# Pair products laid out through a scratch in DRAM instead of copies and DMAs within SBUF

## The chip, the cores and the metric

The kernel runs on one core of a Trainium2 chip. The time is device microseconds for one execution; lower is better. Five engines run their own instruction streams and meet at semaphores: PE (matrix multiply), ACT, DVE, POOL and SP. SP and POOL issue the DMAs here.

## The reference

26 embedding rows per sample are looked up; with the dense input they make 27 vectors of 128 values for each of 2048 samples. The 351 products of pairs of these vectors, and the dense input again, go through three layers.

```
e = jnp.stack([tbl_0[ids[:, 0]], tbl_1[ids[:, 1]], ...], axis=1)
combined = jnp.concatenate([sparse_x, dense_x[:, None, :]], axis=1)
interact = jnp.einsum('bfd,bgd->bfg', combined, combined)
z = interact[:, _TRIU_I, _TRIU_J]
h = jnp.concatenate([z, r_dense_x], axis=1)
h = jnp.maximum(h @ W_top1 + b_top1, 0.0)
h = jnp.maximum(h @ W_top2 + b_top2, 0.0)
y = h @ W_top3
```

## The kernel before

The 2048 samples go in 16 tiles of 128, numbered 0 to 15 here; four tiles make a chunk (`c`, with `k` its tile), two tiles a half (`h`). Every engine walks through the same list of steps for a tile (`STEPS`, line 87): even tiles have one list, odd tiles another, the last two tiles a third and fourth, and `FINAL_STEPS` comes after all tiles. There is no scheduler; each engine does its part of a step in the order of the list and waits on semaphores.

Rows of 20 tables are gathered by POOL (line 499, 20 indirect DMAs for a tile, into two buffers that alternate). In steps T0 to T4 PE transposes four of them at a time into one PSUM bank, `turn_ps` (line 527), and ACT copies them to `xt` (line 700); the bank is single, so T1 on PE waits for ACT's copy of T0, and so on. The 6 small tables are not gathered: in steps L0 to L11 DVE builds masks of ids (line 820, one step pair ahead), PE multiplies table and masks (line 543) and ACT copies the result (line 712). The ids for the masks come by DMA: SP loads those of one table for one half at a time into three slots of `ids_b` (line 337), three lookups ahead (`next_ids`, line 339). In the even tile of each of the halves in the middle SP makes four such loads; the first of them is for the mask that DVE builds in step L4, and PE needs that mask in L6, behind G0.

In steps G0 to G3 PE makes the pair products of 8 groups of four samples (line 567), and ACT and DVE copy them to `gram` (line 675): partition f, free dimensions second vector and sample. The first layer wants them as rows of a contraction dimension, `pairs`, three tiles of 128 partitions: for each second vector j the products with the j vectors before it, on j partitions (`places`, line 106). Vectors 26 to 15 (`COPIED`) are laid out by copies of ACT and DVE, two by each in each of the steps C0, C1, C2 of the next even tile (line 380). Vectors 14 to 1 (`BY_DMA`) go by 14 DMAs from SBUF to SBUF (line 370), which SP issues in threes between the loads of ids. In the next odd tile steps S0 to S2 split `pairs` into two parts, `z_hi` and `z_lo` (lines 743 and 806), and steps E0 to E6 are the three layers (lines 575 to 607), whose scores SP stores (line 400). For the last half nothing comes after to hide this: the copies, then S and E stand in `FINAL_STEPS`, and POOL, which has no more to gather, issues 5 of the 14 DMAs.

Of the kernel before, what the change touches and what calls it, by code (L numbers as in the profile page):

```python
# [23 lines left out]
F32 = mybir.dt.float32  # L24
# [5 lines left out]
P = 128  # L30
# [35 lines left out]

COPIED = list(range(NF, NF - KZ * Q, -1))
COPY_STEPS = 3
BY_DMA = list(range(NF - KZ * Q, 0, -1))

LAST_POOL = BY_DMA[::3]
LAST_SP = [j for j in BY_DMA if j not in LAST_POOL]
IDS = 3
# [13 lines left out]
STEPS = [  # L87
    "T0 L0 C0 T1 L1 C1 T2 L2 C2 T3 L3 T4 L4 S3 L5 G0 L6 G1 L7 G2 G3".split(),
    "T0 L0 T1 L1 T2 L2 T3 T4 L3 S0 S1 S2 G0 G1 E0 E1 E2 E3 G2 E4 E5 G3 E6".split(),
]  # L90

LAST_STEPS = [
    "T0 T1 T2 T3 T4 C0 G0 C1 G1 C2 G2 S3 G3".split(),
    "T0 S0 S1 S2 T1 E0 T2 E1 T3 E2 E3 T4 G0 G1 G2 G3".split(),
]

FINAL_STEPS = "C0 C1 C2 F4 F5 F6 S3 S0 S1 S2 E0 E1 E2 E3 E4 E5 E6".split()

# [7 lines left out]
def places():  # L106

    place = {j: (i // Q, i % Q * QUAD) for i, j in enumerate(COPIED)}
    room = {j: QUAD - j for j in COPIED}
    for j in BY_DMA:  # L110
        best = min((j0 for j0 in room if room[j0] >= j), key=lambda j0: room[j0])
        t, z = place[best]
        place[j] = (t, z + QUAD - room[best])
        room[best] -= j
    return place
# [37 lines left out]
def tile_steps(c, k):  # L153

    halves = lookup_halves(c, k)
    for name in (LAST_STEPS if in_last(c) and k >= HALF else STEPS)[k % HALF]:
        kind, n = name[0], int(name[1:])
        if kind == "L":
            if halves:
                yield kind, *halves[n]  # L160
        elif in_first(c) and (kind in "CSE" and k < HALF or kind == "T" and k == 0):
            continue
        else:
            yield kind, n, 0
# [19 lines left out]
def build(nc, dense_t, ids, ids_t, tables, w1z, w1, b1, w2, b2, w3, y):  # L184
    with ExitStack() as ctx:
# [44 lines left out]
        w2_in = weights_in[:, K1 * H1:K1 * H1 + N1 * H2]  # L230

        turn_ps = psum("turn_ps", [P, TURN * P])
        look_ps = psum("look_ps", [P, TURN * P])
# [34 lines left out]
        s_pairs = [sem(f"s_pairs{b}") for b in range(2)]  # L268
        s_copied = {name: sem(f"s_copied_{name}") for name in ("act", "dve")}
        s_pairs_pool = sem("s_pairs_pool")  # L270
# [88 lines left out]

        def pairs_of(h, j):  # L360

            t, z = PLACE[j]
            p0 = gram_row(h, (j - 1) // GG)
            return pairs[z:z + j, t, :], gram[p0:p0 + j, (j - 1) % GG, :]

        def lay_out_pairs(eng, h, js, done):

            for j in js:
                place, products = pairs_of(h, j)
                eng.dma_start(place, products).then_inc(done, 16)  # L370

        def copy_pairs(name, eng, copy, c, h, n):

            if n == 0:
                half_in_gram(eng, c, h)
                if not (in_first(c) and h == 0):

                    eng.wait_ge(s_split, splits(c, h, K1 - SPLITS))
            for j in COPIED[(0 if name == "act" else 1)::2][n::COPY_STEPS]:
                last = copy(*pairs_of(h, j))  # L380
            last.then_inc(s_copied[name], 1)

        def copies(c, h):

            return c * (2 * COPY_STEPS) + (h + 1) * COPY_STEPS

        def open_pairs(eng, c, h):

            half_in_gram(eng, c, h)
            if not (in_first(c) and h == 0):  # L390

                eng.wait_ge(s_split, splits(c, h, K1 - SPLITS))
                eng.sem_inc(s_load_open, 1)

# [7 lines left out]
        def pairs_laid_out(eng, c, h):  # L402

            if in_last(c) and h == 1:
                eng.wait_ge(s_pairs[h], c * (len(BY_DMA) * 16) + len(LAST_SP) * 16)
                eng.wait_ge(s_pairs_pool, len(LAST_POOL) * 16)
            else:
                eng.wait_ge(s_pairs[h], (c + 1) * (len(BY_DMA) * 16))
            for name in s_copied:
                eng.wait_ge(s_copied[name], copies(c, h))  # L410

# [3 lines left out]
        def _(sp):  # L415
# [26 lines left out]
            def chunk(c):  # L442
                for k in range(TILES):
                    pairs_now = k % HALF == 0 and not (in_first(c) and k == 0)
                    if pairs_now:
                        before = half_before(c, k)
                        open_pairs(sp, *before)

                    loads = [v + IDS for v, e in lookup_halves(c, k) if e == 0 and not (in_last(c) and v + IDS >= NL)]
                    for at in range(0, len(BY_DMA), PAIRS_STEP):  # L450
                        if pairs_now:
                            lay_out_pairs(sp, before[1], BY_DMA[at:at + PAIRS_STEP], s_pairs[before[1]])
                        if loads:
# [18 lines left out]
            chunk(CHUNKS - 1)  # L472

            open_pairs(sp, CHUNKS - 1, 1)
            lay_out_pairs(sp, 1, LAST_SP, s_pairs[1])
# [179 lines left out]
        def take_round(eng, copy, c, k, i, quads, done):  # L655
# [7 lines left out]
            if k % HALF == 0 and i == 0 and not in_first(c):  # L663

                eng.wait_ge(s_pairs[k // HALF], c * (len(BY_DMA) * 16))
                for name in s_copied:
                    eng.wait_ge(s_copied[name], copies(c, k // HALF) - 2 * COPY_STEPS)

# [11 lines left out]
        def _(act):  # L680
# [83 lines left out]
            def chunk(c):  # L764
                for k in range(TILES):
                    for kind, n, e in tile_steps(c, k):
                        if kind == "T":
                            take_batch(c, k, n)
                        elif kind == "L" and e == 1:
                            take_lookup(c, n)  # L770
                        elif kind == "C":
                            copy_pairs("act", act, nc.scalar.copy, *half_before(c, k), n)
# [11 lines left out]
            for kind, n, h in final_steps():  # L784
                if kind == "C":
                    copy_pairs("act", act, nc.scalar.copy, CHUNKS - 1, h, n)
                elif kind == "S":
                    upper_part(CHUNKS - 1, h, n)
# [4 lines left out]
        def _(dve):  # L793
# [88 lines left out]
            def chunk(c):  # L882
                for k in range(TILES):
                    for kind, n, e in tile_steps(c, k):
                        if kind == "L":
                            v1, e1 = divmod(2 * n + e + 2, 2)
                            if not (in_last(c) and v1 >= NL):
                                mask(c, v1, e1)
                        elif kind == "C":
                            copy_pairs("dve", dve, nc.vector.tensor_copy, *half_before(c, k), n)  # L890
                        elif kind == "S":
# [10 lines left out]
            for kind, n, h in final_steps():  # L902
                if kind == "C":
                    copy_pairs("dve", dve, nc.vector.tensor_copy, CHUNKS - 1, h, n)
                elif kind == "S":
                    split_input(CHUNKS - 1, h, n)
# [33 lines left out]
```

## Time and profile before

| | |
|---|---|
| time, median of 3 runs | 465.94 us (465.53 to 466.49) |
| profiled execution, span | 463.8 us |
| PE busy | 368.4 us, 79% |
| ACT busy | 304.3 us, 66% |
| POOL busy | 314.4 us, 68% |
| DVE busy | 235.7 us, 51% |
| mean granted clock of PE | 0.926 |
| DMA, mean over the span | 74 GB/s |

The span goes from the first to the last instruction of the profiled execution; the median is 2.18 us above it. Busy shares are means over a start of about 60 us (tables, weights), fourteen tiles in steady state at about 25 us each, and an end of some 25 us after the last products. A row of a timeline gives the start and the length in us, the engine, the line of the code, the operation, the number of instructions, and in brackets how long the engine had stood idle and what it had waited for.

### The profile page before, as it was taken

To read this page: it belongs to the slowest core of one execution; us is meant where nothing else is said; L and a number is where in the kernel's file an instruction comes from. 1 tells how busy PE (TensorE), PEld (TensorE's weight loads), DVE (VectorE), ACT (ScalarE), POOL (GpSimd) and SP (SyncE) were. 2 spreads that over 40 slices of the span, in tenths; PEclk is the share of its full clock that TensorE was granted. 3 is DMA by queue.
4 is the path that set the end of the run, shared out by engine and by line. 5 is a ranking of instruction groups with operands and counts; after the bars stand their busy time and mean duration, and the time that the engine had idled before them with its cause. 6 is when DMAs were issued, how large, how long until landed. Compare 5 with 4: busy or idle time off the path is not lost.

```text
span 463.8 us, 8403 instructions
## 1 busy us (share of the span) xinstructions
PE 368.4 (79%) x2752; PEld 343.2 (74%) x2752; DVE 235.7 (51%) x694; ACT 304.3 (66%) x674; POOL 314.4 (68%) x333
## 2 busy tenths in 40 slices
PE   0526578979889888979798978898897979687947
PEld 0526478869788888969697878787896969587836
DVE  2528665348553765357453854385536734143332
ACT  1424518697875786687667787678659776776732
POOL 6778777577777777777777777777777777760020
PEclk9987859899899898999899999999899999888969
DMA  6993223123222342134212432133213321220000
GB/s 133 235 239 82 68 67 93 46 65 100 74 65 53 89 98 63 52 76 105 71 52 55 105 76 63 51 95 89 63 51 86 79 51 53 60 52 1 1 10 2
DMA packets 24795, 34.44 MB, mean 74 GB/s; under 512 B 10262, under 2 KB 18638, under 8 KB 24764
## 3 DMA queue, kind: packets, MB, share of 16 engines
q0 software_dynamic: 10400, 21.03, 19.0%
q1 hardware_dynamic: 14364, 13.02, 10.4%
q8 instruction: 17, 0.28, 0.3%
q14 instruction: 14, 0.11, 0.1%
HBM read 33.15 MB, written 0.01 MB: 72 GB/s over the span
## 4 chain that ended last, share of the span: by engine, by line
PE 51%; ACT 32%; SPq 7%; issue 5%; DVE 3%; DMA 2%; ACTq 0%; DVEq 0%
PE gram_ps L567 18%; ACT gram L675 17%; PE look_ps L543 15%; ACT xt L700 10%; PE turn_ps L527 6%; PE shared_ps L575 4%; PE shared_ps L576 4%; PE shared_ps L577 4%; ACT pairs L380 2%; SPq L419 1%; DMA ids_b<-in_ids_t 1%; SPq L438 1%; SPq L436 1%; SPq L370 1%; DVE masks L820 1%
## 5 line engine op out<-in xcount | busy, mean ns | idle before, releaser
L499 POOL DMA_INDIRECT rows<-in_tbl,idx x320 | 310.9, 972 | 102.5 <-issue 101.6
L820 DVE TENSOR_SCALAR masks<-ids_b,row_no 125x256 fp32r<-125x256 int32 x400 | 125.2, 376 | 86.8 <-PE look_ps L543 73.2
L675 ACT COPY gram<-gram_ps 26x104 f32<-26x104 f32 x384 | 128.3, 334 | 41.9 <-PE gram_ps L567 37.3
L543 PE MATMUL look_ps<-masks,table_hi 125*128 125x256 f32 x400 | 120.0, 328 | 36.7 <-DVE table_lo L806 26.2
L567 PE MATMUL gram_ps<-xt 128*128 128x104 f32 x1024 | 125.0, 278 | 4.2 <-ACT xt L700 2.6
L567 PEld LDWEIGHTS gram_ps<-xt 128*128 128x128 f32 x1024 | 121.0, 196 | 6.9 <-ACT xt L700 3.3
L543 PEld LDWEIGHTS look_ps<-masks,table_hi 125*128 125x128 f32 x400 | 85.9, 215 | 40.3 <-issue 25.0
L543 PE MATMUL look_ps<-masks,table_lo 125*128 125x256 f32 x400 | 111.4, 306 | 0.0
L700 ACT COPY xt<-turn_ps 128x512 f32<-128x512 f32 (+1 forms) x92 | 81.2, 921 | 27.8 <-PE turn_ps L527 26.6
L543 PEld LDWEIGHTS look_ps<-masks,table_lo 125*128 125x128 f32 x400 | 86.7, 217 | 0.0
L527 PE MATMUL turn_ps<-ident,rows 128*128 128x128 f32 x304 | 53.5, 303 | 41.1 <-ACT xt L700 41.1
L675 DVE COPY gram<-gram_ps 26x104 f32<-26x104 f32 x128 | 44.2, 345 | 68.8 <-PE gram_ps L567 67.6
L527 PEld LDWEIGHTS turn_ps<-ident,rows 128*128 128x128 f32 x304 | 36.4, 153 | 53.6 <-ACT xt L700 47.8
L712 ACT COPY xt<-look_ps 128x256 f32<-128x256 f32 x48 | 29.5, 615 | 36.8 <-PE look_ps L543 35.7
L575 PE MATMUL shared_ps<-z_hi,w_hi 128*128 128x256 f32 x128 | 39.9, 312 | 7.5 <-DVE z_lo L806 7.0
L576 PE MATMUL shared_ps<-z_lo,w_hi 128*128 128x256 f32 x128 | 37.9, 296 | 0.0
L577 PE MATMUL shared_ps<-z_hi,w_lo 128*128 128x256 f32 x128 | 37.7, 295 | 0.0
L575 PEld LDWEIGHTS shared_ps<-z_hi,w_hi 128*128 128x128 f32 x128 | 26.2, 205 | 10.0 <-DVE z_lo L806 7.5
L756 ACT ACTIVATE whole<-shared_ps,b1s 128x256 f32<-128x256 f32 x32 | 15.2, 473 | 23.8 <-PE shared_ps L577 23.4
L855 DVE CAST h_hi<-whole 128x256 fp32r<-128x256 f32 x32 | 10.3, 321 | 33.2 <-ACT whole L756 33.2
L576 PEld LDWEIGHTS shared_ps<-z_lo,w_hi 128*128 128x128 f32 x128 | 26.4, 206 | 0.0
L577 PEld LDWEIGHTS shared_ps<-z_hi,w_lo 128*128 128x128 f32 x128 | 26.3, 205 | 0.0
(40 smaller groups left out, 227.8 us busy)
## 6 DMA issues: line engine op xcount, KB each, us to landing
ids_b<-in_ids_t SPq DMA_DIRECT2D x48, 125.0 KB
rows<-in_tbl,idx POOLq DMA_INDIRECT x320, 2.5
xt<-in_tbl SPq DMA_DIRECT2D x5, 448.0 KB
dense_x<-in_dense_t SPq DMA_DIRECT2D x8, 128.0 KB, 2.5
gram<-in_w1z SPq DMA_DIRECT2D x1, 768.0 KB, 16.4
xt<-in_tbl SPq DMA_DIRECT2D x1, 560.0 KB
gram<-in_W_top SPq DMA_DIRECT2D x1, 512.0 KB, 18.0
xt<-in_tbl SPq DMA_DIRECT2D x5, 52.0 KB
```

The source lines that it names most:

```text
L499: pool.indirect_dma_start(rows[:, k % 2, slot, :], None, tables[f], bass.IndirectOffsetOnAxis(ap=idx[:, k, f:f + 1], axis=0),).then_inc(s_ ...
L527: last = nc.tensor.transpose(turn_bank(c, k, i)[:, j * P:(j + 1) * P], rows[:, k % 2, ROWS.index(f), :], ident[:])
L543: last = nc.tensor.matmul(look_ps[:, 0:HS], (table_hi, table_lo)[part][:, table_at[f] + e * PART[f] + k, :], masks[:, e, k, :], start=firs ...
L567: last = nc.tensor.matmul(gram_ps[:, r % 2, j, 0:Q * NF], xt[:, k, grp * Q:(grp + 1) * Q, :].rearrange("p q f -> p (q f)"), xt[:, k, grp * ...
L575: nc.tensor.matmul(out, w_hi, x_hi, start=start, stop=False)
L576: nc.tensor.matmul(out, w_hi, x_lo, start=False, stop=False)
L577: return nc.tensor.matmul(out, w_lo, x_hi, start=False, stop=stop)
L675: last = copy(gram[to:to + NF, :, samples].rearrange("p g s -> p s g"), gram_ps[p0:p0 + NF, r % 2, :, at:at + GG])
L700: last = nc.scalar.copy(xt[:, k, :, f:f + (n - 1) * step + 1:step].rearrange("p s f -> p f s"), turn_bank(c, k, i)[:, at * P:(at + n) * P] ...
L712: nc.scalar.copy(xt[:, k:k + HALF, :, LF[v % NL]], look_ps[:, 0:HS].rearrange("p (k s) -> p k s", k=HALF)).then_inc(s_look_taken, 1)
L756: last = nc.scalar.activation(whole[:, u % 2, :], shared_ps[:, b, 0:HS], ACT.Relu, bias=b1s[:, u:u + 1])
L820: last = nc.vector.tensor_scalar(masks[:, e, k, :], ids_b[:, slot, :], row_no[:, row_kind[LOOKED[f]], at:at + 1], None, ALU.is_equal)
```

## The change

`gram` is written as before. SP then stores the half's products to a scratch in DRAM, `products`, by two DMAs (`put_aside`), waits until both have landed (`open_pairs`), and loads them back by nine DMAs (`lay_out_pairs`). Each of the nine brings a band of up to three second vectors as three side by side blocks: 26, 23, 20, ... 2 partitions, 3 KB a row. All copies of ACT and DVE into `pairs`, the steps C0 to C2 and their semaphores are gone. SP issues three bands, then a load of ids, and so on; the fourth load comes after the last band. For the last half SP issues bands 26, 20, 14, 8, 2 and POOL 23, 17, 11, 5. `gram` can be written again once the store has landed.

```
-    "T0 L0 C0 T1 L1 C1 T2 L2 C2 T3 L3 T4 L4 S3 L5 G0 L6 G1 L7 G2 G3".split(),
+    "T0 L0 T1 L1 T2 L2 T3 L3 T4 L4 S3 L5 G0 L6 G1 L7 G2 G3".split(),
...
-    "T0 T1 T2 T3 T4 C0 G0 C1 G1 C2 G2 S3 G3".split(),
+    "T0 T1 T2 T3 T4 G0 G1 G2 S3 G3".split(),
...
-FINAL_STEPS = "C0 C1 C2 F4 F5 F6 S3 S0 S1 S2 E0 E1 E2 E3 E4 E5 E6".split()
+FINAL_STEPS = "F4 F5 F6 S3 S0 S1 S2 E0 E1 E2 E3 E4 E5 E6".split()
...
+        def put_aside(sp, c, h):
+
+            half_in_gram(sp, c, h)
+            if not in_first(c):
+                sp.wait_ge(s_pairs[h], c * (len(BANDS) * 16))
+            sp.sem_inc(s_load_open, 1)
+            for half_j in range(2):
+                p0 = gram_row(h, half_j)
+                sp.dma_start(products[h, :, half_j * GG:(half_j + 1) * GG, :],
+                             gram[p0:p0 + NF, :, :]).then_inc(s_aside[h], 16)
...
+        def lay_out_pairs(eng, h, tops, done):
+
+            for top in tops:
+                z = PLACE[top][1]
+                n = min(KZ, top)
+                eng.dma_start(pairs[z:z + top, KZ - n:KZ, :], products[h, 0:top, top - n:top, :]).then_inc(done, 16)
...
         def open_pairs(eng, c, h):
 
-            half_in_gram(eng, c, h)
+            eng.wait_ge(s_aside[h], (c + 1) * 32)
             if not (in_first(c) and h == 0):
 
                 eng.wait_ge(s_split, splits(c, h, K1 - SPLITS))
-                eng.sem_inc(s_load_open, 1)
+            eng.sem_inc(s_load_open, 1)
...
                     if pairs_now:
                         before = half_before(c, k)
+                        put_aside(sp, *before)
                         open_pairs(sp, *before)
...
-                    for at in range(0, len(BY_DMA), PAIRS_STEP):
+                    for at in range(0, len(BANDS), PAIRS_STEP):
                         if pairs_now:
-                            lay_out_pairs(sp, before[1], BY_DMA[at:at + PAIRS_STEP], s_pairs[before[1]])
+                            lay_out_pairs(sp, before[1], BANDS[at:at + PAIRS_STEP], s_pairs[before[1]])
                         if loads:
                             next_ids(sp, c, loads.pop(0))
+                    for v in loads:
+                        next_ids(sp, c, v)
```

SP's instructions at the start of an even tile in the loop, before: three DMAs within SBUF, then the first load of ids (`s_mask1` tells that its slot is free).

```order
L392 ISA [waits s_gram_act0,s_gram_dve0,s_gram_act1,s_gram_dve1]
L370 DMA pairs<-gram 14x256 [waits s_split]
L370 DMA pairs<-gram 13x256
L370 DMA pairs<-gram 12x256
L341 ISA
L337 ISA [waits s_mask1]
L337 DMA ids_b<-in_ids_t 125x256
```

The same place after:

```order
L361 REGISTER_ALU [waits s_gram_act0,s_gram_dve0,s_gram_act1,s_gram_dve1]
L365 DMA products<-gram 26x3328 [waits s_pairs1]
L365 DMA products<-gram 26x3328
L377 REGISTER_ALU
L380 ISA [waits s_aside1]
L373 DMA pairs<-products 26x768 [waits s_split]
L373 DMA pairs<-products 23x768
L373 DMA pairs<-products 20x768
L338 ISA
L334 ISA [waits s_mask1]
L334 DMA ids_b<-in_ids_t 125x256
```

In front of the load of ids there now stand two stores, the wait for their landing (`s_aside1`) and three bands.

ACT's instructions in the same even tile, before: its copies from `turn_ps` (steps T0 to T3) with the copies into `pairs` between them.

```order
L700 COPY xt<-turn_ps 128x4x128 [waits s_turned0]
L711 ISA
L712 COPY xt<-look_ps 128x256 [waits s_look]
L380 COPY pairs<-gram 24x256
L380 COPY pairs<-gram 18x256
L692 REGISTER_ALU
L700 COPY xt<-turn_ps 128x4x128 [waits s_turned0]
L380 COPY pairs<-gram 22x256
L380 COPY pairs<-gram 16x256
L692 REGISTER_ALU
L700 COPY xt<-turn_ps 128x4x128 [waits s_turned0]
```

The same place after:

```order
L688 COPY xt<-turn_ps 128x4x128 [waits s_turned0]
L699 ISA
L700 COPY xt<-look_ps 128x256 [waits s_look]
L680 REGISTER_ALU
L688 COPY xt<-turn_ps 128x4x128 [waits s_turned0]
L680 REGISTER_ALU
L688 COPY xt<-turn_ps 128x4x128 [waits s_turned0]
```

Nothing stands between ACT's copies of the transposes any more but the copy of a lookup.

SP's last DMAs, for the last half, before:

```order
L370 DMA pairs<-gram 13x256 [waits s_gram_act0,s_gram_dve0,s_gram_act1,s_gram_dve1,s_split]
L370 DMA pairs<-gram 12x256
L370 DMA pairs<-gram 10x256
L370 DMA pairs<-gram 9x256
L370 DMA pairs<-gram 7x256
L370 DMA pairs<-gram 6x256
L370 DMA pairs<-gram 4x256
L370 DMA pairs<-gram 3x256
L370 DMA pairs<-gram 1x16x16
```

and after:

```order
L365 DMA products<-gram 26x3328 [waits s_gram_act0,s_gram_dve0,s_gram_act1,s_gram_dve1,s_pairs1]
L365 DMA products<-gram 26x3328
L373 DMA pairs<-products 26x768 [waits s_aside1,s_split]
L373 DMA pairs<-products 20x768
L373 DMA pairs<-products 14x768
L373 DMA pairs<-products 8x768
L373 DMA pairs<-products 2x512
```

Nine issues in a row became two, a wait for a landing, and five.

## Rows read from the trace of the kernel before

**Rows 1.** The page: shares of the chain that ended last, by engine and line.

```profile
PE 51%; ACT 32%; SPq 7%; issue 5%; DVE 3%; DMA 2%; ACTq 0%; DVEq 0%
PE gram_ps L567 18%; ACT gram L675 17%; PE look_ps L543 15%; ACT xt L700 10%; PE turn_ps L527 6%; PE shared_ps L575 4%; PE shared_ps L576 4%; PE shared_ps L577 4%; ACT pairs L380 2%; SPq L419 1%; DMA ids_b<-in_ids_t 1%; SPq L438 1%; SPq L436 1%; SPq L370 1%; DVE masks L820 1%
```

**Rows 2.** Everything on `pairs`: count, ns shortest/median/longest, first and last start.

```profile
L370 SPq DMA_DIRECT2D pairs<-gram x107: 545/718/962, 99.7 to 446.1; - x107
L380 DVE COPY pairs<-gram x48: 278/286/507, 100.1 to 441.3; 25x256 f32<-25x256 f32 x8, 19x256 f32<-19x256 f32 x8, 23x256 f32<-23x256 f32 x8, 17x256 f32<-17x256 f32 x8
L380 ACT COPY pairs<-gram x48: 395/402/409, 101.3 to 441.8; 26x256 f32<-26x256 f32 x8, 20x256 f32<-20x256 f32 x8, 24x256 f32<-24x256 f32 x8, 18x256 f32<-18x256 f32 x8
```

**Rows 3.** Timeline of ACT in tile 8, steps C1, T2, C2.

```profile
254.89 0.81 ACT L380 COPY pairs<-gram 24x256 f32<-24x256 f32 x2
255.61 1.03 ACT L700 COPY xt<-turn_ps 128x512 f32<-128x512 f32 x1
256.45 0.81 ACT L380 COPY pairs<-gram 22x256 f32<-22x256 f32 x2
```

**Rows 4.** Timeline of PE in tile 8: T2, T3, T4, G0, start of L6.

```profile
254.46 0.66 PE L527 MATMUL turn_ps<-ident,rows 128*128 128x128 f32 x4 [0.32 <-ACT xt L700]
...
256.70 0.66 PE L527 MATMUL turn_ps<-ident,rows 128*128 128x128 f32 x4 [0.56 <-ACT xt L700]
...
258.54 0.65 PE L527 MATMUL turn_ps<-ident,rows 128*128 128x128 f32 x4 [0.23 <-ACT xt L700]
...
261.03 1.93 PE L567 MATMUL gram_ps<-xt 128*128 128x104 f32 x16
262.73 0.36 PE L543 MATMUL look_ps<-masks,table_hi 125*128 125x256 f32 x1
```

**Rows 5.** Timeline of PE in tile 4: step T3.

```profile
156.19 0.97 PE L527 MATMUL turn_ps<-ident,rows 128*128 128x128 f32 x4
```

**Rows 6.** Timeline of SP in tile 8: first three DMAs, first load of ids.

```profile
250.96 2.52 SPq L370 DMA_DIRECT2D pairs<-gram  x3
253.86 0.29 SPq L337 DMA_DIRECT2D ids_b<-in_ids_t  x1
```

**Rows 7.** Timeline of DVE in tile 8: the mask of step L4.

```profile
260.28 1.14 DVE L820 TENSOR_SCALAR masks<-ids_b,row_no 125x256 fp32r<-125x256 int32 x4 [0.64 <-PE look_ps L543]
```

**Rows 8.** DMA queues, 62.2 to 63.4 us: packets, MB, share of 16 engines.

```profile
q1 hardware_dynamic: 93, 0.10, 24.2%
```

**Rows 9.** DMA queues, 268 to 269 us.

```profile
q1 hardware_dynamic: 135, 0.12, 39.7%
```

**Rows 10.** SP's own waits; and the page's DMA issues, with us to landing.

```profile
SPq L185 <- DMA out_y<-whole: 0.9, 1, 0.9
...
dense_x<-in_dense_t SPq DMA_DIRECT2D x8, 128.0 KB, 2.5
```

**Rows 11.** Timelines of POOL and PE: last gather of tile 13, its T0.

```profile
364.03 0.94 POOL L499 DMA_INDIRECT rows<-in_tbl,idx  x1 [0.30 <-issue]
...
369.09 0.60 PE L527 MATMUL turn_ps<-ident,rows 128*128 128x128 f32 x4
```

**Rows 12.** Everything on `rows`: from issue to landing.

```profile
DMA to landing us min/median/max: 2.4/2.5/2.6
```

**Rows 13.** Timelines of DVE and ACT in tile 14: G2, C2, G2 and G3, next T0.

```profile
412.24 0.69 DVE L675 COPY gram<-gram_ps 26x104 f32<-26x104 f32 x2 [0.47 <-PE gram_ps L567]
...
412.76 0.82 ACT L380 COPY pairs<-gram 22x256 f32<-22x256 f32 x2
413.60 4.10 ACT L675 COPY gram<-gram_ps 26x104 f32<-26x104 f32 x12
417.73 1.01 ACT L700 COPY xt<-turn_ps 128x512 f32<-128x512 f32 x1
```

**Rows 14.** Timelines of SP, POOL and ACT after the last products.

```profile
439.95 6.66 SPq L370 DMA_DIRECT2D pairs<-gram  x9
...
440.56 2.61 POOL L370 DMA_DIRECT2D pairs<-gram  x5 [25.48 <-ACT gram L675]
...
447.77 1.01 ACT L743 CAST z_hi<-pairs 128x256 fp32r<-128x256 f32 x3 [2.77 <-DMA pairs<-gram]
```

More of the change, by code:

```diff
@@ L64 @@
 BATCHES = len(TURNS)
[L67 to L72, printed above, removed]
+BANDS = list(range(NF, 0, -KZ))
+LAST_POOL = BANDS[1::2]
+LAST_SP = BANDS[0::2]
 IDS = 3
@@ L106, in places @@
 def places():
[L108 to L114, printed above, removed]
+    place, z = {}, 0
+    for top in BANDS:
+        for j in range(top, max(top - KZ, 0), -1):
+            place[j] = (KZ - 1 - (top - j), z)
+        z += top
+    assert z <= P and len(place) == NF
     return place
@@ L160, in tile_steps @@
                 yield kind, *halves[n]
-        elif in_first(c) and (kind in "CSE" and k < HALF or kind == "T" and k == 0):
+        elif in_first(c) and (kind in "SE" and k < HALF or kind == "T" and k == 0):
             continue
@@ L230, in build @@
         w2_in = weights_in[:, K1 * H1:K1 * H1 + N1 * H2]
+        products = nc.dram_tensor("products", (2, NF, NF, HS), F32, kind="Internal").ap()
         turn_ps = psum("turn_ps", [P, TURN * P])
@@ L268, in build @@
         s_pairs = [sem(f"s_pairs{b}") for b in range(2)]
-        s_copied = {name: sem(f"s_copied_{name}") for name in ("act", "dve")}
+        s_aside = [sem(f"s_aside{b}") for b in range(2)]
         s_pairs_pool = sem("s_pairs_pool")
@@ L358, in gram_row @@
             return (half_j * 2 + h) * QUAD
[L360 to L374, printed above, removed]
-                half_in_gram(eng, c, h)
[L376 to L385, printed above, removed]
+        def put_aside(sp, c, h):
[12 more added lines that the diff above has]
+                eng.dma_start(pairs[z:z + top, KZ - n:KZ, :], products[h, 0:top, top - n:top, :]).then_inc(done, 16)
         def open_pairs(eng, c, h):
-            half_in_gram(eng, c, h)
+            eng.wait_ge(s_aside[h], (c + 1) * 32)
             if not (in_first(c) and h == 0):
                 eng.wait_ge(s_split, splits(c, h, K1 - SPLITS))
-                eng.sem_inc(s_load_open, 1)
+            eng.sem_inc(s_load_open, 1)
         def store_scores(sp, c, h):
@@ L404, in pairs_laid_out @@
             if in_last(c) and h == 1:
-                eng.wait_ge(s_pairs[h], c * (len(BY_DMA) * 16) + len(LAST_SP) * 16)
+                eng.wait_ge(s_pairs[h], c * (len(BANDS) * 16) + len(LAST_SP) * 16)
                 eng.wait_ge(s_pairs_pool, len(LAST_POOL) * 16)
             else:
-                eng.wait_ge(s_pairs[h], (c + 1) * (len(BY_DMA) * 16))
-            for name in s_copied:
-                eng.wait_ge(s_copied[name], copies(c, h))
+                eng.wait_ge(s_pairs[h], (c + 1) * (len(BANDS) * 16))
         block = ctx.enter_context(nc.Block())
@@ L472, in _ @@
             chunk(CHUNKS - 1)
+            put_aside(sp, CHUNKS - 1, 1)
             open_pairs(sp, CHUNKS - 1, 1)
@@ L663, in take_round @@
             if k % HALF == 0 and i == 0 and not in_first(c):
-                eng.wait_ge(s_pairs[k // HALF], c * (len(BY_DMA) * 16))
-                for name in s_copied:
-                    eng.wait_ge(s_copied[name], copies(c, k // HALF) - 2 * COPY_STEPS)
+                eng.wait_ge(s_aside[k // HALF], c * 32)
             eng.wait_ge(s_gram[r % 2], half_rounds(c, r) + 1)
@@ L770, in chunk @@
                             take_lookup(c, n)
-                        elif kind == "C":
-                            copy_pairs("act", act, nc.scalar.copy, *half_before(c, k), n)
                         elif kind == "S":
@@ L784, in _ @@
             for kind, n, h in final_steps():
-                if kind == "C":
-                    copy_pairs("act", act, nc.scalar.copy, CHUNKS - 1, h, n)
-                elif kind == "S":
+                if kind == "S":
                     upper_part(CHUNKS - 1, h, n)
@@ L888, in chunk @@
                                 mask(c, v1, e1)
-                        elif kind == "C":
-                            copy_pairs("dve", dve, nc.vector.tensor_copy, *half_before(c, k), n)
                         elif kind == "S":
@@ L902, in _ @@
             for kind, n, h in final_steps():
-                if kind == "C":
-                    copy_pairs("dve", dve, nc.vector.tensor_copy, CHUNKS - 1, h, n)
-                elif kind == "S":
+                if kind == "S":
                     split_input(CHUNKS - 1, h, n)
```

## Prediction, before the changed kernel was run

> **What bounds the kernel now.** I read the chain that ended last first [rows 1]: PE has half of it, ACT a third, in turns, and ACT's copies into `pairs` only 2%, some 9 us. So the question is not how long these copies are but where PE stands still because of one. Next come ACT and PE side by side in an even tile of the steady state, tile 8 [rows 3, 4]. PE's transposes T1 to T4 each wait for ACT to empty the one bank of the step before, so there ACT's order is PE's order; from L4 on PE runs through G0 to G3 without a gap of that kind. Then I look for what would limit PE if ACT were faster. Two things do: POOL, which gathers one row block every 1.25 us (0.94 and a pause of 0.30) whatever the others do [rows 11], and SP, whose loads of ids feed DVE's masks [rows 6, 7]. Last, the end, where SP's nine issues stand in the path alone [rows 14].
>
> **The copies that go, in even tiles.** ACT loses 6 copies of 402 ns in a half, 2.4 us, DVE 6 of 286 ns [rows 2]. DVE's are hidden: its mask of L4 waits for PE's lookup, not for DVE [rows 7]. Of ACT's, C1 is what counts. PE's T2 ends at 254.46 + 0.66 = 255.12, but ACT copies it only from 255.61, when C1 (from 254.89, 0.81) is done [rows 3, 4]. Without C1 the copy starts 0.5 earlier, and PE's idle 0.56 ahead of T3 goes down to a hand-over of 0.06. C2 ends at 257.26, just before T3's transposes end at 257.36: hidden, nothing. C0 costs about 0.1 in the same way (part of the 0.32 ahead of T2). Together **0.57 us** in such a tile; what is left of the waits is ACT's own copy of 1.03. I count four such tiles (6, 8, 10, 12), which repeat this pattern. In tiles 2 and 4 PE works at the lower of its clock levels around T3 (transposes 0.97 instead of 0.66, and no wait for ACT stands there [rows 5]), so ACT was not late; I take 0.1 each. Tile 0 has no pairs to lay out.
>
> **What SP's queue does to that gain.** The first load of ids was issued 2.9 us after SP's first DMA of the tile (253.86 against 250.96 [rows 6]). Now two stores, their landing and three bands stand in front, in one queue. On this clock, with 0 at 250.96, DVE needs the ids at 9.3 (260.28) for its mask, less 0.57 if PE is early; PE needs the mask when G0 ends, 261.03 + 1.93 = 262.96, at 12.0, less 0.57 is 11.4 [rows 4, 7]. The mask takes 1.14.
>
> *Issues.* DMAs with one side in DRAM show 0.29 [rows 6], those within SBUF 0.72 [rows 2]. The bands have DRAM on one side; I take 0.4, and keep 0.72 for the slow end.
> *Rate.* While only a load of ids ran, 93 packets of 1 KB took 24.2% of 16 engines in 1.2 us: 4.6 engine-us, 50 ns a packet [rows 8]. With the dense load beside it 39.7% in 1.0 us for 135 packets, of which some 18 are the few bytes of completions, is 54 ns [rows 9]. I take 52 ns a KB on an engine.
> *How many engines.* The load of ids has 125 rows, and 24.2% of 16 is 3.9: it runs on about a quarter to a third of them, not on all. 5 is the only equal share of 125 in that region. I estimate that 26 rows run on 13 engines, and that 23, which has no equal shares, runs on one. The other end is that it spreads like the rest, and the load of ids is then hardly held up.
> *Landing of the store.* It is the first big store in this kernel, so it has no row. The store of the scores, 1 KB to DRAM, had landed 0.9 us after SP began to wait [rows 10]; that puts 1.0 between an issue and its data.
>
> The sum: store data from 1.0; four rows of 13 KB on an engine, 52 KB, 2.7; landed at 3.7, SP goes on at 3.8. Bands at 3.8, 4.2 and 4.6, the ids at 5.3 (0.3 of waits between them as before). The band of 23 rows starts at 5.2 and keeps one engine for 69 KB, 3.6, to 8.8; the band of 20 takes 0.3 of that engine; then come the 25 KB of the ids that this engine carries, 1.3: landed at 10.4. Mask 1.14 and two hand-overs of 0.05: PE can begin L6 at 11.65. That is 0.25 later than it would want, and 0.35 earlier than before. So of the 0.57 **0.35 is left**: four tiles 1.4, with tiles 2 and 4 (whose L6 comes late enough) **1.6 us**. The fast end (no queue behind one engine) keeps 4 x 0.57 + 0.2 = 2.5. The slow end (54 ns, issues of 0.72): store landed at 3.8, bands at 3.9, 4.6 and 5.35, the 23 rows from 5.6 to 9.35, ids at 11.05, L6 at 12.3: a loss of 0.3 in four tiles, 1.2. Later loads of a tile have the same queue but more time, since PE wants their masks only in the next tile; I cost them at nothing. Their cover is G1 and G2: a mask that comes later than these holds up DVE's copies of the products behind it, and then PE's G3.
>
> POOL caps the gain: the last rows of tile 13 land at 364.03 + 2.5 = 366.5, and T0 of tile 13 starts at 369.09 [rows 11, 12]. So PE can come forward by 2.56 there and no further. 1.6 fits, 2.5 just so.
>
> **The last two tiles.** In tile 14 ACT is late itself: PE had finished G2 at 412.24 (DVE starts then), ACT comes to it only at 413.60, after C1 and C2 of 0.82 each, and T0 of tile 15 follows at 417.73, right behind [rows 13]. Without the copies ACT takes G1 when PE has it, some 0.2 earlier than now, and goes on to G2 at once, at about 412.55: **1.05 us**, which everything after inherits. No load of ids stands in this tile. Its `pairs` are wanted only at S0 of tile 15, over 15 us after SP can begin.
>
> **The end.** Before, SP began at 439.95, and ACT's first cast of `pairs` came at 447.77 [rows 14], 7.8 later. Now: store data 440.95 to 443.65, SP at 443.75; five bands, the last issued at 445.35, landed by 446.6. POOL began 0.6 after SP and took 0.52 for an issue [rows 14], so its four go out from 444.35 to 446.4 and land by 447.7 if the rows are spread; if its band of 23 has one engine, 444.35 + 1.2 + 3.6 = 449.15. Between 0 and +1.4; I take **+0.6**.
>
> Sum: -1.6 - 1.05 + 0.6 = -2.05 us on the profiled 463.8, so 461.75; the median stands 2.18 above the span: **463.9 us**.
>
> **Rivals.**
> *1, slower: the store lands late.* SP stands at the landing and the ids stand behind SP. Each microsecond more is one microsecond in four tiles, nearly half that or more in tiles 2 and 4 once some 0.5 of slack there is used up, and one at the end. The gain is gone at 0.4 us. For it speaks that a dense load of 128 KB lands 2.5 us after its issue [rows 10], with some 0.4 of data (8 rows of 1 KB on an engine): a fixed 2.1 instead of my 1.0. With 1.1 more: -2.05 + 5 x 1.1 + 2 x 0.6 = +4.65, **470.6**. Against it speaks the 0.9 of the one store that there is, a small one.
> The Trainium skill (DMA: Bandwidth & Descriptors, Anatomy of one DMA — SWDGE (gpsimd) path) puts a fixed cost of about 2.0 us on a DMA, most of it the receipt of the write, heaviest in HBM. By that rule the time would be this rival's; the one store in this trace, at 0.9, does not agree with it.
> *2, no change: the queue gives back what the copies gave.* At 54 ns a KB with issues of 0.5 L6 begins where it began before, at 12.0; then -0.2 - 1.05 + 0.6 = -0.65, **465.3**. For it: my landing of the ids has a margin of only 0.35 over three rough terms.
> *3, faster still: the band of 23 is spread.* Then the ids are in time, POOL's pace is met at tile 13, and POOL's bands at the end cost nothing: -2.5 - 1.05 + 0 = -3.55, **462.4**. Against it stands the load of ids, which is not spread over all engines either.
>
> **How the numbers follow.** The likeliest is the forecast with 0.36, rival 3 has 0.16, both faster by over 0.2% (0.93 us, about what a measurement of this kernel can tell from no change): 0.52. Rival 2: 0.20. Rival 1, in which I also count a slower rate: 0.28. For 8 in 10 the range goes from rival 3 with a little more, 462.0, to rival 1's price, 470.6.
>
> **What would show it.** The copies of line 380 gone and PE's wait ahead of T3 in even tiles near 0.1: the copies' step. The first load of ids issued some 5 us after SP's first store, and DVE's mask of L4 waiting for `ids_b` until about 10.4: the queue's. T0 of tile 13 between 366.5 and 368: the cap. Tile 15's T0 copy 1.05 closer to tile 14's: the last tiles. `z_hi` 8 to 9 us after the first store at the end. The prediction is wrong if the store has landed later than 4.1 us after SP's first issue, or if the lower clock level covers other stretches than before: a transposing step at that level costs 0.3 more.

## The result, and the profile after

| | before | after |
|---|---|---|
| time, median | 465.74 us (463.99 to 466.49, 4 runs) | 484.78 us (483.61 to 485.55, 4 runs) |
| profiled execution, span | 463.8 us | 483.2 us |
| PE busy | 368.4 us, 79% | 373.9 us, 77% |
| ACT busy | 304.3 us, 66% | 286.2 us, 59% |
| DVE busy | 235.7 us, 51% | 221.8 us, 46% |
| mean granted clock of PE | 0.926 | 0.915 |

The changed kernel is slower: 1.0427 times the time before (95% interval 1.0386 to 1.0468). The forecast was 463.9 us, in a range of 462.0 to 470.6; the sign was wrong and the time lies 14 us above the range. ACT and DVE lost the work that the change takes away, 18 and 14 us of it, and the kernel did not get faster by it.

The page of the changed kernel, shares of the chain that ended last, beside [rows 1]:

```profile
PE 43%; ACT 25%; DMA 16%; SPq 7%; issue 4%; DVE 4%; POOL 0%; ACTq 0%; DVEq 0%; POOLq 0%
ACT gram L663 17%; PE gram_ps L557 16%; PE look_ps L533 11%; DMA ids_b<-in_ids_t 9%; DMA products<-gram 7%; ACT xt L688 6%; PE turn_ps L517 5%; PE shared_ps L565 4%; PE shared_ps L566 3%; PE shared_ps L567 3%; DVE masks L804 2%; SPq L405 1%; SPq L424 1%; SPq L422 1%; SPq L373 1%
```

DMA went from 2% to 16%: two transfers now stand in the chain, the load of ids (9%, 1% before) and the store into the scratch (7%). Tile 8 shows how. First SP's timeline there, which answers to [rows 6]:

```profile
260.52 0.72 SPq L365 DMA_DIRECT2D products<-gram  x2
265.96 0.92 SPq L373 DMA_DIRECT2D pairs<-products  x3
267.24 0.27 SPq L334 DMA_DIRECT2D ids_b<-in_ids_t  x1
```

Then the timelines of DVE and PE in the same tile, which answer to [rows 4, 7]:

```profile
272.87 1.28 DVE L804 TENSOR_SCALAR masks<-ids_b,row_no 125x256 fp32r<-125x256 int32 x4 [4.28 <-DMA ids_b<-in_ids_t]
...
263.95 0.66 PE L517 MATMUL turn_ps<-ident,rows 128*128 128x128 f32 x4 [0.22 <-ACT xt L688]
...
265.80 0.66 PE L517 MATMUL turn_ps<-ident,rows 128*128 128x128 f32 x4
...
270.14 1.93 PE L557 MATMUL gram_ps<-xt 128*128 128x104 f32 x16
274.30 0.49 PE L533 MATMUL look_ps<-masks,table_hi 125*128 125x256 f32 x1 [2.23 <-DVE masks L804]
```

PE's wait ahead of T3 (265.80) is gone, as forecast. But SP got on from the store only at 265.96, 5.44 us after it had issued it; the ids were issued at 267.24 and came 5.5 us later; DVE stood 4.28 us for them, and PE 2.23 us for DVE's mask. PE's L6 begins 13.78 us after SP's first DMA of the tile, 11.77 before (262.73 against 250.96 [rows 4, 6]). All six even tiles in which SP has a half to lay out and ids to load (2 to 12) look like this, as DVE's and PE's waits over the whole span say (us in total, times, longest):

```profile
DVE masks L804 <- DMA ids_b<-in_ids_t: 37.3, 11, 9.1
...
PE look_ps L533 <- DVE masks L804: 22.4, 7, 7.8
```

One of PE's seven waits, of 7.8, belongs to the start and was there before. The other six are 14.6 us, between 2.12 and 2.81 each.

The rest is PE's clock. Windows of the changed kernel (from and to, length, busy time of PE, PEld, DVE, ACT and POOL, granted clock, DMA share, GB/s): from T0 of tile 2 to T0 of tile 14, and the 3.5 us from L6 of tile 8 on.

```profile
98.24:419.05 320.81, 271.70 (x2067) 253.31 (x2065) 154.51 (x468) 208.01 (x465) 234.81 (x247) 0.95 0.35 87
...
274.00:277.50 3.50, 3.20 (x15) 3.23 (x16) 3.29 (x10) 0.13 (x1) 2.81 (x3) 0.55 0.35 89
```

The same stretch of tiles in the kernel before:

```profile
97.28:397.27 299.99, 263.71 (x2066) 246.96 (x2065) 165.52 (x504) 221.66 (x501) 227.18 (x239) 0.97 0.28 72
```

Behind the wait in tile 8, PE ran at a granted clock of 0.55, that is nearly all of the stretch at the lower of its levels (1.2 GHz, not 2.4); before, it had 1.00 there. In tiles 4, 6, 10 and 12 too a stretch at the lower level begins at this wait or right behind it. Over the twelve tiles a mean of 0.95 on 320.81 us is 16 us of full speed not granted, against 9 us before (0.97 on 299.99). PE's busy time says much the same: 271.70 us against 263.71, 8.0 more.

So the 20.8 us that these twelve tiles got longer are 14.6 of waits for masks, some 7 of lower clock, less 2.5 that PE waits less for ACT in the T steps (41.1 us before, 38.6 after); some 1.7 I do not assign. Before tile 2 there are 1.0 more, tile 14 is 2.6 shorter and tile 15 with the end 0.25 longer: 19.4 in all, the difference of the spans.

At the end of the kernel the timelines of SP, POOL and ACT answer to [rows 14]:

```profile
458.26 0.71 SPq L365 DMA_DIRECT2D products<-gram  x2
463.24 1.68 SPq L373 DMA_DIRECT2D pairs<-products  x5
...
463.80 2.08 POOL L373 DMA_DIRECT2D pairs<-products  x4 [37.44 <-DMA products<-gram]
...
467.45 1.02 ACT L731 CAST z_hi<-pairs 128x256 fp32r<-128x256 f32 x3 [6.58 <-DMA pairs<-products]
```

`z_hi` comes 9.2 us after SP's first DMA, 7.8 before.

### The profile page after: what moved, and what is told of

It reads as the page before. It is cut to its first block, busy times and chain, and to the rows that moved or that the text cites. A ratio compares the mean times of both kernels' runs of the same rounds, so it can differ in the third digit from the quotient of the medians.

```text
span 483.2 us, 8180 instructions
## 1 busy us (share of the span) xinstructions
PE 373.9 (77%) x2752; PEld 347.4 (72%) x2752; DVE 221.8 (46%) x646; ACT 286.2 (59%) x626; POOL 311.4 (64%) x332
## 4 chain that ended last, share of the span: by engine, by line
PE 43%; ACT 25%; DMA 16%; SPq 7%; issue 4%; DVE 4%; POOL 0%; ACTq 0%; DVEq 0%; POOLq 0%
ACT gram L663 17%; PE gram_ps L557 16%; PE look_ps L533 11%; DMA ids_b<-in_ids_t 9%; DMA products<-gram 7%; ACT xt L688 6%; PE turn_ps L517 5%; PE shared_ps L565 4%; PE shared_ps L566 3%; PE shared_ps L567 3%; DVE masks L804 2%; SPq L405 1%; SPq L424 1%; SPq L422 1%; SPq L373 1%
## 5 line engine op out<-in xcount | busy, mean ns | idle before, releaser
L557 PE MATMUL gram_ps<-xt 128*128 128x104 f32 x1024 | 130.4, 285 | 4.1 <-ACT xt L688 2.4
L557 PEld LDWEIGHTS gram_ps<-xt 128*128 128x128 f32 x1024 | 126.3, 202 | 6.8 <-ACT xt L688 3.3
L517 PE MATMUL turn_ps<-ident,rows 128*128 128x128 f32 x304 | 51.8, 296 | 39.5 <-ACT xt L688 38.6
L517 PEld LDWEIGHTS turn_ps<-ident,rows 128*128 128x128 f32 x304 | 34.8, 148 | 53.1 <-ACT xt L688 47.2
L373 POOL DMA_DIRECT2D pairs<-products x4 | 2.1, 530 | 37.4 <-DMA products<-gram 37.4
```

Of the source, the lines that this page charges most:

```text
L517: last = nc.tensor.transpose(turn_bank(c, k, i)[:, j * P:(j + 1) * P], rows[:, k % 2, ROWS.index(f), :], ident[:])
L557: last = nc.tensor.matmul(gram_ps[:, r % 2, j, 0:Q * NF], xt[:, k, grp * Q:(grp + 1) * Q, :].rearrange("p q f -> p (q f)"), xt[:, k, grp * ...
```

## The experiments

Two theories stood at the start. **The queue:** the ids stand in SP's one queue behind a store, its landing, and a band of 23 rows that one DMA engine carries alone. **The traffic:** the trip through DRAM slows all transfers of the tile, gathers and ids with them, wherever they stand. Seven kernels were run. Each is compared with runs of the kernel before on the same chip; the last one was run once.

**The first load of ids ahead of the store.** All else is as in the changed kernel.

```diff
+                    loads = [v + IDS for v, e in lookup_halves(c, k) if ...]
                     if pairs_now:
                         before = half_before(c, k)
+                        if loads:
+                            next_ids(sp, c, loads.pop(0))
                         put_aside(sp, *before)
                         open_pairs(sp, *before)
-                    loads = [v + IDS for v, e in lookup_halves(c, k) if ...]
```

> The changed kernel with one thing moved: SP issues the first load of ids of an even tile before the two stores, not behind the store's landing and three bands; the other loads keep their places. Theory A (SP's queue: the ids stand behind the round trip): DVE's mask of L4 waits for PE alone again, PE's 2.1 to 2.8 us ahead of L6 are gone, and the copies' gain comes through: 462 to 465 us. The second load then stands where the first one stood and lands about 12.3 us after the first store, where DVE wants it at about 12.7, so a wait of a few tenths may show in some tiles. Theory B (the traffic itself: 0.7 MB out and 0.4 MB back in a half slow the loads of ids and the gathers wherever they stand): DVE still waits for ids and the time stays above 475 us.

Measured: 462.8 us, 0.996 of the time before (0.9913 to 1.0008). The whole loss is gone by moving one load, with all the traffic in place (91 GB/s from T0 of tile 2 to T0 of tile 14, 87 in the changed kernel); so it is the queue. The waits of this kernel (us in total, times, longest):

```profile
PEld turn_ps L519 <- DMA rows<-in_tbl,idx: 9.4, 5, 2.9
...
DVE masks L806 <- DMA ids_b<-in_ids_t: 9.9, 2, 9.2
```

Timelines of POOL and PE in this kernel, the last gather of tile 13 and T0 of that tile:

```profile
365.81 0.95 POOL L491 DMA_INDIRECT rows<-in_tbl,idx  x1 [0.30 <-issue]
...
368.45 0.66 PE L519 MATMUL turn_ps<-ident,rows 128*128 128x128 f32 x4 [2.61 <-DMA rows<-in_tbl,idx]
```

DVE waits for ids only in the start any more. And a new wait has come: PE for gathered rows. T0 of tile 13 starts 2.64 us after POOL issued the last gather for it: POOL's pace is the bound now.

**No copies, nothing else.** The kernel before without the copies of line 380, so that the products with vectors 15 to 26 are not laid out.

```diff
-            for j in COPIED[(0 if name == "act" else 1)::2][n::COPY_STEPS]:
-                last = copy(*pairs_of(h, j))
-            last.then_inc(s_copied[name], 1)
+            eng.sem_inc(s_copied[name], 1)
```

> The kernel before without the 12 copies of a half into pairs; their waits and semaphores stay, the 14 DMAs too. It leaves out the products with vectors 15 to 26. This is what the copies cost by themselves. If my price for them holds (0.57 us in four even tiles, 0.2 in two others, 1.05 in tile 14): 2.5 to 3.5 us below the kernel before, some 462 to 463. Theory C (ACT's copies were covered, and what was saved there was never there): within 0.9 us of the kernel before.

Measured: 463.67 us, 0.9978 (0.9932 to 1.0023). This is what the copies are worth when nothing takes their place: at most 0.7%. The 2.5 to 3.5 us that were expected did not come: 0.83 us less is inside what theory C had said, and inside the noise. The trace tells why it is so little, and that theory C is not the reason. POOL's last gather of tile 13 and PE's T0 of that tile:

```profile
365.38 0.94 POOL L497 DMA_INDIRECT rows<-in_tbl,idx  x1 [0.30 <-issue]
...
368.08 0.66 PE L525 MATMUL turn_ps<-ident,rows 128*128 128x128 f32 x4 [2.27 <-DMA rows<-in_tbl,idx]
```

From T0 of tile 8 to G0 of tile 8 PE took 11.56 before, 11.07 here: 0.49 were gained in such a tile, and then, in tile 13, PE stood 2.27 us for the gather. From T0 of tile 2 to T0 of tile 14 it took 297.3 us, 300.0 before.

**The bands of 23 and 17 cut.** As the changed kernel, but each of these two bands goes as 16 rows and the rest.

```diff
+PIECES = {top: ((0, 16), (16, top)) if top in (23, 17) else ((0, top),) for top in BANDS}
...
-                eng.dma_start(pairs[z:z + top, KZ - n:KZ, :], products[h, 0:top, top - n:top, :]).then_inc(done, 16)
+                for r0, r1 in PIECES[top]:
+                    eng.dma_start(pairs[z + r0:z + r1, KZ - n:KZ, :], products[h, r0:r1, top - n:top, :]).then_inc(done, 16)
```

> The changed kernel with the bands of 23 and 17 rows cut into 16 + 7 and 16 + 1 rows, so that none of them has to run on a single DMA engine; SP's order is the same. If the load of ids was held up by the 23 rows on one engine behind which its own share stood: it lands about 2.5 us after its issue at 6.7 to 7.1, at 9.5 instead of 12.3; DVE's wait goes from over 4 us to about 1, PE's ahead of L6 is gone, time 462 to 466. If the landing of the store alone did the harm (ids late wherever the bands run): no more than 2 us better than the changed kernel, above 480.

Measured: 467.68 us, 1.0065 (1.0008 to 1.0122). Timelines of SP, DVE and PE in tile 8:

```profile
252.41 0.72 SPq L372 DMA_DIRECT2D products<-gram  x2
257.92 1.38 SPq L381 DMA_DIRECT2D pairs<-products  x4
259.67 0.27 SPq L341 DMA_DIRECT2D ids_b<-in_ids_t  x1
...
263.42 1.14 DVE L812 TENSOR_SCALAR masks<-ids_b,row_no 125x256 fp32r<-125x256 int32 x4 [2.81 <-DMA ids_b<-in_ids_t]
...
264.71 0.36 PE L541 MATMUL look_ps<-masks,table_hi 125*128 125x256 f32 x1 [0.77 <-DVE masks L812]
```

The store still takes 5.5 us and SP issues one DMA more in front of the ids, yet DVE begins the mask 3.75 us after their issue, not 5.63. PE's wait shrinks from 2.23 to 0.77, and the span from 483.2 to 466.2: 17 of the 19 us. The Trainium skill (DMA: Bandwidth & Descriptors, Why a DMA increments its semaphore by 16 and not by 1) says that a DMA from SP runs on the largest number of engines, up to 16, that divides the row counts of both its sides: 1 for 23 rows, 16 and 7 for the pieces. This run agrees with it.

**Bands straight from `gram`.** No scratch, no copies; a band goes within SBUF from `gram` to `pairs`, in ten DMAs, since `gram` has a half of its vectors in another place.

```diff
-                eng.dma_start(pairs[z:z + top, KZ - n:KZ, :], products[h, 0:top, top - n:top, :]).then_inc(done, 16)
+                for half_j, j0, j1 in PIECES[top]:
+                    p0, t0 = gram_row(h, half_j), KZ - top
+                    eng.dma_start(pairs[z:z + top, j0 + t0:j1 + t0, :],
+                                  gram[p0:p0 + top, j0 - half_j * GG:j1 - half_j * GG, :]).then_inc(done, 16)
...
-            eng.wait_ge(s_aside[h], (c + 1) * 32)
+            half_in_gram(eng, c, h)
```

> The changed kernel without the scratch: the same bands, but straight from gram to pairs within SBUF, ten DMAs (the band of 14 crosses the two parts of gram and takes two), no store, no copies; gram is freed by the bands. Theory A: the first load of ids goes out some 2.9 us after SP's first DMA as in the kernel before; the band of 23 may hold one of its engines for 3 us, so it lands at 8 to 9, in time. Gain of the copies in full, and at the end five issues of 0.7 instead of nine: 459 to 463 us. If the copies' gain is an illusion (C): about 465.

Measured: 460.35 us, 0.9901 (0.9857 to 0.9945), faster than both kernels. Timelines of SP and DVE in tile 8, then of SP and ACT at the end:

```profile
248.58 2.37 SPq L370 DMA_DIRECT2D pairs<-gram  x3
251.34 0.30 SPq L341 DMA_DIRECT2D ids_b<-in_ids_t  x1
...
258.04 1.14 DVE L800 TENSOR_SCALAR masks<-ids_b,row_no 125x256 fp32r<-125x256 int32 x4 [1.39 <-PE look_ps L529]
...
435.87 4.59 SPq L370 DMA_DIRECT2D pairs<-gram  x6
...
441.60 1.02 ACT L727 CAST z_hi<-pairs 128x256 fp32r<-128x256 f32 x3 [3.08 <-DMA pairs<-gram]
```

The ids are issued 2.8 us after SP's first DMA, as in the kernel before, and DVE's mask waits for PE, not for them, though the band of 23 rows is not cut here either. At the end `z_hi` comes 5.7 us after SP's first DMA (7.8 before): six issues of SP, not nine, and no landing in between. So the bands were a good idea; what cost the time was the scratch between.

**A store of 1/13.** Is the landing of the store a matter of its bytes, or a fixed price?

```diff
...
+            wide = GG if in_first(c) else 1
             for half_j in range(2):
                 p0 = gram_row(h, half_j)
-                sp.dma_start(products[h, :, half_j * GG:(half_j + 1) * GG, :],
-                             gram[p0:p0 + NF, :, :]).then_inc(s_aside[h], 16)
+                sp.dma_start(products[h, :, half_j * GG:half_j * GG + wide, :],
+                             gram[p0:p0 + NF, 0:wide, :]).then_inc(s_aside[h], 16)
```

> The changed kernel with 1/13 of the store: after the first half each of SP's two stores takes only the first second vector of its group, 26 rows of 1 KB instead of 13 KB, so the products of the others stay those of the first half (that part of the result is left out). Queue, wait for the landing, bands and loads of ids stay. In the changed kernel SP's first band of tile 8 goes out 5.4 us after the first store and the ids are issued at 6.7. Theory A, the landing is the time that the bytes need: 12/13 of them are gone, so the first band goes out 1.5 to 2.0 us after the first store, the ids land at about 9 (12.25 before), DVE waits for ids under 1 us, and the time is 463 to 467. Theory B, a store to DRAM needs some 2 us or more whatever its size: the first band goes out at 2.7 to 3.5, the ids land at about 10, DVE waits 1 us or more, and the time is 466 to 471.

Measured: 468.28 us, 1.0049 (1.0018 to 1.008). This time is in the second theory's range, but the expectation did not count that this kernel fills both halves of the scratch in full in tile 2; that makes this tile 31.1 us long, some 9 more than the 22.0 of the others of these kernels. Without it the time would be about 459, an estimate. Timelines of SP and DVE in tile 8:

```profile
257.08 0.72 SPq L374 DMA_DIRECT2D products<-gram  x2
259.08 0.92 SPq L382 DMA_DIRECT2D pairs<-products  x3
260.36 0.27 SPq L335 DMA_DIRECT2D ids_b<-in_ids_t  x1
...
266.27 1.14 DVE L813 TENSOR_SCALAR masks<-ids_b,row_no 125x256 fp32r<-125x256 int32 x4 [1.11 <-DMA ids_b<-in_ids_t]
```

The first band goes out 2.00 us after the first store, at the edge of what the bytes theory had said and below the other's 2.7. So 3.44 of the 5.44 us belong to the 48 KB that an engine has less (four rows of 1 KB for four of 13 KB): 72 ns a KB. The ids still need 5.9 us behind the band of 23, but now they come 9.2 us after the store and PE waits for nothing; tile 8 is 20.07 us long, 24.13 in the changed kernel. Either part alone, the long store or the band on one engine, nearly fits into the slack; both together do not.

**Both mendings at once:** ids first and bands cut; the edit is the first and the third together.

> Both mendings of the changed kernel at once: the first load of ids ahead of the stores, and the bands of 23 and 17 rows cut into 16 and 7, 16 and 1. Theory A, with the first load out of the way SP's queue no longer matters and gather pace and the end are what is left: no wait of DVE for ids in the steady state, 461.5 to 463.5, that is the ids-first kernel less at most 1 us at the end from POOL's band of 23. Theory B, the bands on one engine hold up something else too (later loads of ids, the splits of the pairs): 459 to 461, below the ids-first kernel by 2 us or more.

Measured: 464.37 us, 0.9982 (0.9947 to 1.0018), above what the first theory had said; its interval overlaps that of the ids-first kernel. POOL's last gather of tile 13 and PE's T0 of it, in a profiled execution of 458.5 us:

```profile
362.90 0.94 POOL L499 DMA_INDIRECT rows<-in_tbl,idx  x1 [0.30 <-issue]
...
365.67 0.60 PE L527 MATMUL turn_ps<-ident,rows 128*128 128x128 f32 x4
```

Here, too, T0 follows the last gather by 2.8 us. From T0 of tile 2 to T0 of tile 14 it takes 298.1 us, the ids-first kernel 297.8. Its profiled execution is 3.9 us shorter because tile 2 begins 2.3 us earlier, ahead of any band, and because no stretch at the lower clock level falls into tile 14 (14.8 us long, 17.0 there). The second theory, that the one-engine band holds up something else as well, finds no support: there is no wait for it, and at the end the cut bands even cost POOL two issues more (`z_hi` 10.3 us after the store here and in the third experiment, 9.2 in the changed kernel).

**The same store in another order of rows.** Bytes, row size and rows per engine stay; products 0 to 12 of both groups go first, then 13 to 25.

```diff
-            for half_j in range(2):
-                p0 = gram_row(h, half_j)
-                sp.dma_start(products[h, :, half_j * GG:(half_j + 1) * GG, :],
-                             gram[p0:p0 + NF, :, :]).then_inc(s_aside[h], 16)
+            for f0 in (0, NF // 2):
+                for half_j in range(2):
+                    p0 = gram_row(h, half_j) + f0
+                    sp.dma_start(products[h, f0:f0 + NF // 2, half_j * GG:(half_j + 1) * GG, :],
+                                 gram[p0:p0 + NF // 2, :, :]).then_inc(s_aside[h], 16)
...
```

> The changed kernel with the store of a half cut in four by rows: products 0 to 12 of both groups, then 13 to 25 of both. Bytes, rows of 13 KB and rows on each of 13 engines (four) stay; only which rows go at the same time changes: 13 neighbouring partitions instead of every second one of 26. SP issues four stores, so the last goes out some 0.65 us later. In the changed kernel of tile 8 the first band goes out 5.4 us after the first store, of which by the thin-store kernel 3.4 are bytes. Theory A, an engine or the scratch in DRAM takes 66 to 71 ns for a KB wherever it lies in SBUF: the first band goes out 5.4 to 6.1 us after the first store, and the time is 484 to 489. Theory B, the rows share a way out of SBUF that neighbouring partitions have in common (the Trainium skill, SBUF — State Buffer, section Door 1: the DMA port swizzle, gives four neighbouring partitions one of 16 ports; 26 reach 7 of them, 13 only 4): the bytes then need up to 7/4 of 3.4, that is 6.0 us, the first band goes out at 7.5 to 8.7, and the time is 495 to 510, as each of six even tiles ends 2 to 3 us later.

Measured: 508.93 us in one run (the kernel before 466.93 beside it). SP's timeline in tile 8:

```profile
270.51 3.68 SPq L366 DMA_DIRECT2D products<-gram  x4
278.61 0.92 SPq L374 DMA_DIRECT2D pairs<-products  x3
```

All stores of this kernel (count, ns shortest/median/longest, first and last start):

```profile
L366 SPq DMA_DIRECT2D products<-gram x32: 298/804/1652, 102.1 to 481.3; - x32
```

Its DMA queue from the first store to the first band, 270.51 to 278.6 us (packets, MB, share of 16 engines):

```profile
q1 hardware_dynamic: 104, 0.69, 42.7%
```

All stores of the changed kernel:

```profile
L365 SPq DMA_DIRECT2D products<-gram x16: 298/334/365, 100.7 to 458.6; - x16
```

Its DMA queue over the same steps, 260.52 to 265.9 us:

```profile
q1 hardware_dynamic: 78, 0.69, 52.2%
```

The first band goes out 8.10 us after the first store, not 5.44, inside what the second theory had said and outside the first's; in tiles 2, 4, 6 and 10 it is 7.4 to 7.7, in tile 12 9.6. The same 0.69 MB kept the engines busy for 0.427 x 16 x 8.09 = 55 us instead of 0.522 x 16 x 5.38 = 45. So what a KB costs depends on which rows go at the same time: neighbours cost more. That agrees in sign with the Trainium skill (SBUF — State Buffer, Door 1: the DMA port swizzle), by which four neighbouring partitions share one port. It is not shown that the way out of SBUF is the reason: neighbouring rows also lie nearer to each other in the scratch, and no run takes the two apart. But the 10 us are 0.8 on each of 13 engines; most of the other 1.9 went with SP's issues, whose median rose from 334 to 804 ns, which neither theory had foreseen. Whether the slower rows held the issues back stays open.

## Why the prediction was wrong

Point by point, by its own steps:

- **The copies that go, in even tiles: right, a little high.** Forecast 0.57 in such a tile; PE's way from T0 to G0 in tile 8 fell from 11.56 to 11.08 in the changed kernel, and 0.49 to 0.51 in the kernels without the scratch's loss. The wait ahead of T3 is gone, that ahead of T2 went from 0.32 to 0.22. Tile 4, put at 0.1, gained 1.3 (12.34 to 11.05): no stretch at the lower clock level falls into its T steps any more.
- **The landing of the store: wrong, and this step decided.** The prediction let SP go on 3.8 us after the first issue: 1.0 to the data, 52 ns a KB on an engine, four rows. It took 5.44. The packets of tile 8 in the trace say where: 13 rows go at a time, as estimated; the first begins 0.79 us after the issue, the last ends at 4.87, and SP goes on 0.57 later. So the data took 4.1 us where the sum had 2.7, and what follows the last byte 0.57 where it had 0.1; only the way to the data was a little shorter than its 1.0. The thin store agrees: some 1.7 us with hardly any bytes (forecast 1.1), and 72 ns a KB. The 52 ns had been read from loads of ids [rows 8, 9], which go the other way, in rows of 1 KB and not 13, and spread over SBUF in another way; that the order of rows matters, the last experiment shows, and for the other two no run does. I took rows of a load for the price of a store.
- **From there to the ids: nearly right.** SP needed 1.28 us to issue the bands and the ids, forecast 1.5. The ids came 5.5 us after their issue, forecast 5.1, and the band of 23 on one engine is the reason, as forecast and as the cut bands show. Sum of the whole: 5.44 + 1.28 + 5.52 + 0.11 + 1.28 + 0.15 = 13.78 to PE's L6 (landing, issues, ids, hand-over, mask, hand-over); forecast 11.65. Of the 2.13 that it is later, 1.64 are the landing. The sum also misread [rows 4]: L6 began at 262.73, not when G0 ends at 262.96, so at 11.77 and not 12.0 on its clock; of the 0.35 that it left to each of four tiles, 0.12 stand.
- **The slow end of this step: too near.** It went to 12.3 with a rate only 4% above the one taken. The sum had six terms from far rows and a margin of 0.35; its slow end should have been that of the store's terms, not of the issues.
- **The clock: named, not priced.** "The lower clock level covers other stretches" stood under what would make the prediction wrong, with 0.3 for a transposing step. It cost some 7 us, in stretches of which five begin where PE had stood waiting. With its wait of 2.2 us tile 8 got 3.55 longer. The other kernels go with this: over the same twelve tiles the granted clock is 0.97 to 0.98 in the five whose waits for masks are gone or at most 1.05 us, 0.96 in the thin-store kernel with one wait of 7.1 in tile 2, and 0.92 in the last experiment, where six of them last 3.5 to 7.0.
- **POOL's cap: the bound was right, its place was not fixed.** In the four kernels without the queue's loss T0 of tile 13 stands 2.6 to 2.8 us behind the last gather (5.06 in the kernel before [rows 11], and 2.5 is what a gather needs to land [rows 12]), between 365.67 and 368.45; forecast 366.5 to 368. It moves with POOL's own start, which differs by 3 us between these executions. This is why removing the copies alone gave 0.2%, and at most 0.7%.
- **The last two tiles: right.** The way from PE's T0 of tile 14 to ACT's T0 copy of tile 15 was 20.46 us before [rows 13], 19.41 without the copies and 19.28 with the ids first: 1.05 and 1.18 gained, 1.05 forecast. In the changed kernel it is 17.17, since this time no stretch at the lower clock level falls into tile 14 (granted clock 1.00 from T0 to T0, 0.80 before).
- **The end: wrong by a size.** +1.4 instead of +0.6, at the end of the range that was given. SP went on 5.0 us after its first store, POOL 5.5, not 4.4; its four issues took 2.1, and its last band landed 2.0 after its issue.
- **The rivals.** Rival 1, the store lands late, had the sign, the place and the mechanism, but was priced at 470.6 with a landing 1.1 us later and all its terms at full clock. The landing was 1.64 later, and 7 us of lower clock came on top. The rule of the Trainium skill that stood behind it (DMA: Bandwidth & Descriptors, Anatomy of one DMA — SWDGE (gpsimd) path) is written for DMAs that POOL issues, and this store is SP's; it pointed the right way for a reason that these runs bear out in part: in the chain of the thin-store kernel the last store has landed 1.45 us after its issue, 4.88 us in the changed kernel; what was fixed is under the rule's 2.0 us, and the bytes did the rest. Rival 3, the band of 23 spread, is what its own experiment shows not to be so. Rival 2 had L6 at 12.0; it began 1.8 later.

Two causes are shown, by runs that take away one each: SP's order with the long store in front, and the band on one engine. The clock's share is read from the trace; no run changed it alone, so that the wait brings the lower level on is likely and not shown.

## What to carry to other kernels

Before a landing is put into a queue, list what stands behind it on that queue and how much slack the first consumer has: here one load of ids behind a store cost 19 us, and issuing it ahead of the store gave all of it back. Cut the rows of a DMA so that they divide over many engines (16 and 7, not 23), and take a store's rate from a store out of the same partitions, not from a load. And ask first what would be next: without the copies the time fell by 0.8 us of 464.5, and by 3.2 at most, since the gathers stood right behind.

## What the runs showed that was not expected

- A store of 0.69 MB from 26 partitions at a time took 66 ns a KB of engine time (45 us for 676 KB), 50 to 54 for the loads of ids; from 13 neighbouring partitions it took 82 (55 us).
- SP's issue of a store took 0.33 us (median) in the changed kernel, and 0.80 and up to 1.65 us when four stores of neighbouring rows followed each other.
- A stretch at the lower clock level stood at or right behind PE's wait in five of six even tiles: over twelve tiles PE lost 14.6 us by waiting, and half as much again by its clock.
